# Softmax sums apart from the value products in a fused two-layer block: another bank, another order on TensorE

### What is the reference?

```python
q = jnp.einsum('bsd,hdk->bhsk', query, Wq) / scale
k = jnp.einsum('bsd,hdk->bhsk', key, Wk) / scale
v = jnp.einsum('bsd,hdk->bhsk', value, Wv)
scores = jnp.einsum('bhsk,bhtk->bhst', q, k)
scores = jnp.where(mask[:, None, :, :] == 0, jnp.float32(-1000000000.0), scores)
attn = jax.nn.softmax(scores, axis=-1)
out = jnp.einsum('bhst,bhtk->bhsk', attn, v)
out = jnp.transpose(out, (0, 2, 1, 3)).reshape(query.shape[0], query.shape[1], D)
return out @ Wu + bu

# the whole: x [4, 512, 128], ctx [4, 154, 128]
x = x + tanh(g_xattn[0]) * xattn0(layernorm(x), ctx, ctx, mask)   # the above
x = x + tanh(g_ffn[0])   * moe(layernorm(x))        # 8 experts, top 2, hidden 256
x = x + tanh(g_xattn[1]) * xattn1(layernorm(x), ctx)
x = x + tanh(g_ffn[1])   * fp8_ffn(layernorm(x))
```

### What does the change do?

For the first tile the value products go to bank 7 (which also takes the turned maxima, in other columns) and the sums stay in bank 6. The step `av` is split into `av` (values) and `as` (sums), and TensorE's list places them apart: of the first tile, the sums of units 0 and 1 come where unit 0's values and sums stood, all other sums and all values come in one run behind the scores. `max:1:1` now precedes `sc:1`, and `proj` precedes `cen`. Of the second tile, units 0 and 1 are taken in one run behind `sc:1:3`. VectorE reduces `row:1:2` ahead of the shift `max:1`. The reciprocal of the first tile waits for the sums alone; the scaling waits for the values and for the last turned maxima.

```diff
--- before.py
+++ after.py
@@ -243,8 +243,11 @@
 
             return t.rearrange("p (b r k) -> p b r k", r=ROWS // DK, k=DK)[:, :, r, :]
 
-        def av_place(s):
-            return ps[:, AVB[s], 0:2 * P]
+        def value_place(s):
+            return ps[:, 7, 2 * P:3 * P] if s == 0 else ps[:, AVB[s], 0:P]
+
+        def sum_place(s):
+            return ps[:, AVB[s], P:2 * P]
 
         def down_place(s, e):
 
@@ -276,9 +279,9 @@
             "kdiag_zero dve_step pool_step bias_ready rest_bias_ready score_mm probs_ready")
 
         var_ready, rstd_ready = tile_sems("var_ready rstd_ready")
-        (xn_ready, q_mm, q_hi_set, q_lo_set, q_turned, q_front, q_back, row_mm, max_done, max_tr, q_shifted, av_mm,
+        (xn_ready, q_mm, q_hi_set, q_lo_set, q_turned, q_front, q_back, row_mm, max_done, max_tr, q_shifted, sum_mm, av_mm,
          att_t_ready, y0_mm) = tile_sems(
-            "xn_ready q_mm q_hi_set q_lo_set q_turned q_front q_back row_mm max_done max_tr q_shifted av_mm "
+            "xn_ready q_mm q_hi_set q_lo_set q_turned q_front q_back row_mm max_done max_tr q_shifted sum_mm av_mm "
             "att_t_ready y0_mm")
         (xn1_tr, xhi_ready, xlo_ready, gate_mm, gap_ready, th_ready, up_mm, h_ready, down_mm, added) = tile_sems(
             "xn1_tr xhi_ready xlo_ready gate_mm gap_ready th_ready up_mm h_ready down_mm added")
@@ -299,8 +302,10 @@
             "tensor": listed("""
                 warm:7:9 kx x_t fill:7:2 wq fill:7:2 k_cp fill:7:6 q q:1 vx fill:0:1 rb q_t kc v1 row q_t:1
                 row:0:1 z row:0:2 max row:0:3 sc sc:0:1 row:1
-                av max:0:1 row:1:1 row:1:2 sc:0:2 av:0:1 row:1:3 max:1 sc:0:3 sc:0:4 av:0:2 av:0:3 av:0:4 sc:1
-                sc:1:1 max:1:1 cen proj av:1 sc:1:2 sc:1:3 av:1:1 xn1_t sc:1:4 av:1:2 av:1:3 av:1:4 up up:0:1 wqk
+                as as:0:1 max:0:1 row:1:1 row:1:2 sc:0:2 row:1:3 max:1 sc:0:3 sc:0:4
+                as:0:2 as:0:3 av as:0:4 av:0:1 av:0:2 av:0:3 av:0:4 max:1:1 sc:1 sc:1:1
+                proj cen sc:1:2 sc:1:3 av:1 as:1 av:1:1 as:1:1 xn1_t sc:1:4 av:1:2 as:1:2 av:1:3 as:1:3 av:1:4 as:1:4
+                up up:0:1 wqk
                 proj:1 gate up:0:2 down up:0:3 xn1_t:1 down:0:1 gate:1 up:1 down:0:2 down:0:3 up:1:1 up:1:2 x2_t
                 down:1 s1 up:1:3 down:1:1 down:1:2 down:1:3 p1_t x2_t:1 o1 s1:1 warm:7:4 p1_t:1 warm:7:1 o1:1 xq
                 warm:7:8 xq:1 y1 warm:7:4 y1:1
@@ -308,7 +313,7 @@
             "vector": listed("""
                 norm0 k_lo mask rq k_back k_f k_f:0:1 q_lo k_f:0:2 k_f:0:3 q_lo:1 q_back k_b:0:0 row
                 row:0:1 max vr row:0:2
-                scales row:0:3 row:1 max:0:1 row:1:1 max:1 row:1:2 row:1:3 attn max:1:1 proj norm1 xn1 xn1_t w_fp8
+                scales row:0:3 row:1 max:0:1 row:1:1 row:1:2 max:1 row:1:3 attn max:1:1 proj norm1 xn1 xn1_t w_fp8
                 attn:1 proj:1 norm1:1 gate xn1:1 pick xn1_t:1 down down:0:1 down:0:2 gate:1 down:0:3 pick:1 norm2
                 down:1 s1 down:1:1 down:1:2 down:1:3 norm2:1 p1_t o1 s1:1 norm3 sum:1 p1_r:1 xn3 p1_t:1 peak o1:1 norm3:1
                 xq_e xq_w xn3:1 xq peak:1 xq_e:1 xq_w:1 xq:1 yb x4 yb:1 x4:1
@@ -771,10 +776,14 @@
                                         ).then_inc(s_up_set, 1)
 
             def normalize(s, _):
-                dve.wait_ge(av_mm[s], 1)
-                o = av_place(s)
-                settled(nc.vector.reciprocal(inv_sum[:, s, :], o[:, P:2 * P]))
-                nc.vector.tensor_tensor(att_t[:, s, :], o[:, 0:P], inv_sum[:, s, :], ALU.mult
+                dve.wait_ge(sum_mm[s], 1)
+                if s == 1:
+                    dve.wait_ge(av_mm[s], 1)
+                settled(nc.vector.reciprocal(inv_sum[:, s, :], sum_place(s)))
+                if s == 0:
+                    dve.wait_ge(av_mm[s], 1)
+                    dve.wait_ge(max_tr[ST - 1], NG // 2)
+                nc.vector.tensor_tensor(att_t[:, s, :], value_place(s), inv_sum[:, s, :], ALU.mult
                                         ).then_inc(att_t_ready[s], 1)
 
             def project(s, _):
@@ -1089,31 +1098,45 @@
                                                     skip_group_check=True)
                 last.then_inc(score_mm, 1)
 
+            def by_heads(s, u, o, weights, start, stop):
+
+                for j in range(HG):
+                    r = slice(ROWS * j, ROWS * j + ROWS)
+                    last = nc.tensor.matmul(o[r, :], weights(j), probs[:, s, u, P * j:P * j + P], start=start, stop=stop,
+                                            skip_group_check=True)
+                return last
+
             def weighted_v(s, u):
 
+                pe.wait_ge(probs_ready, UNITS * s + u + 1)
+                if u == 0:
+                    pe.wait_ge(v_ready, 2)
+                    if s == 1:
+                        pe.wait_ge(max_done[s], NG)
+                if s == 0 and u == 0:
+                    pe.wait_ge(q_shifted[1], 1)
+
+                def columns_of(j):
+                    return v_col[:, P * u + ROWS * j:P * u + ROWS * j + ROWS] if u < NG else vrest_col[:, j, :]
+
+                last = by_heads(s, u, value_place(s), columns_of, u == 0, u == NG)
+                if u == NG:
+                    last.then_inc(av_mm[s], 1)
+
+            def summed(s, u):
 
                 pe.wait_ge(probs_ready, UNITS * s + u + 1)
                 if u == 0:
                     pe.wait_ge(v1_copied, 1)
                     pe.wait_ge(v_ready, 2)
-                    if s == 1:
-                        pe.wait_ge(max_done[s], NG)
-                if u == 0:
                     pe.wait_ge(pool_zeros, 2)
-                o = av_place(s)
-                for part in range(2):
-                    for j in range(HG):
-                        r = slice(ROWS * j, ROWS * j + ROWS)
-                        at = P * u + ROWS * j
-                        if u < NG:
-                            v = v_col[:, at:at + ROWS] if part == 0 else one_col[:, ROWS * u:ROWS * u + ROWS]
-                        else:
-                            v = vrest_col[:, j, :] if part == 0 else onerest_col[:, :]
-                        last = nc.tensor.matmul(o[r, P * part:P * part + P], v, probs[:, s, u, P * j:P * j + P],
-                                                start=(u == 0 and part == 0), stop=(u == NG and part == 1),
-                                                skip_group_check=True)
+
+                def columns_of(j):
+                    return one_col[:, ROWS * u:ROWS * u + ROWS] if u < NG else onerest_col[:, :]
+
+                last = by_heads(s, u, sum_place(s), columns_of, u == 0 and s == 0, u == NG)
                 if u == NG:
-                    last.then_inc(av_mm[s], 1)
+                    last.then_inc(sum_mm[s], 1)
 
             def project(s, _):
                 pe.wait_ge(rest_in, 16)
@@ -1245,7 +1268,7 @@
                  "q": queries,
                  "kc": context_features, "cen": centred_weights,
                  "z": context_projections, "v1": second_values, "row": row_scores, "rb": row_masks, "max": turn_max, "sc": scores,
-                 "av": weighted_v, "proj": project, "wqk": query_weights, "xn1_t": turn_xn1,
+                 "av": weighted_v, "as": summed, "proj": project, "wqk": query_weights, "xn1_t": turn_xn1,
                  "gate": gate_logits,
                  "up": up, "down": down, "x2_t": turn_x2, "s1": s1, "p1_t": turn_p1, "o1": o1, "xq": turn_xb,
                  "y1": y1})
```

### Where does the old version spend its time?

One profiled execution on the slowest core, in us unless ns is written; L12 is line 12 of the kernel. 1 busy time (PEld: TensorE's weight loads), 2 busy tenths in 40 slices (PEclk: granted clock), 3 DMA queues, 4 the chain that ended last, 5 costly groups with the idle time before them and its releaser, 6 DMA issues.

```text
span 52.7 us, 1507 instructions; the slowest of 8 cores (51.7 to 52.7 us)
## 1 busy us (share of the span) xinstructions
PE 46.9 (89%) x555; PEld 34.3 (65%) x555; DVE 36.7 (70%) x125; ACT 29.7 (56%) x70; POOL 25.9 (49%) x56
## 2 busy tenths in 40 slices
PE   4999999999999999999999999999999795997400
PEld 2337696856566696666799998999998542633000
DVE  2925689988983577644892788598967867976740
ACT  0760675694997298986998261428196405215300
POOL 4997399619898998445473400000760034263200
PEclk9999999999999999999999999999999999999999
DMA  0396799999610000000000000000000000000011
GB/s 0 71 322 82 191 202 313 297 330 317 267 51 0 0 0 12 6 6 0 12 0 0 0 0 0 0 12 0 0 6 0 0 0 0 0 0 0 0 50 50
DMA packets 1735, 3.42 MB, mean 65 GB/s; under 512 B 192, under 2 KB 1344, under 8 KB 1472
## 3 DMA queue, kind: packets, MB, share of 16 engines
q1 hardware_dynamic: 1440, 3.12, 21.5%
q10 hardware_dynamic: 288, 0.22, 1.3%
HBM read 3.20 MB, written 0.13 MB: 63 GB/s over the span
## 4 chain that ended last, share of the span: by engine, by line
PE 77%; DVE 11%; issue 3%; ACT 2%; POOL 1%; DVEq 0%
PE ps L1176 12%; PE ps L1112 9%; PE ps L1232 8%; PE ps L1043 5%; PE ps L1078 5%; PE ps L1158 4%; PE ps L1046 3%; PE ps L1159 3%; PE ps L1083 3%; PE ps L1160 3%; DVE acc L826 3%; PE ps L1241 2%; DVE x L863 1%; PE ps L1121 1%; PE ps L1087 1%
## 5 line engine op out<-in xcount | busy, mean ns | idle before, releaser
L380 POOL TENSOR_TENSOR rstd<-mv,half_neg 128x1 f32<-128x1 f32 (+1 forms) x7 | 4.1, 583 | 14.7 <-DVE mv L672 14.6
L1232 PE MATMUL ps<-const-float32-0.0 128*128 128x512 bf16 x26 | 8.4, 465 | 0.8 <-PEq L1314 0.8
L1176 PE MATMUL ps<-w_sb,h_sb 128*128 128x128 f32 x64 | 8.4, 279 | 0.0
L1176 PEld LDWEIGHTS ps<-w_sb,h_sb 128*128 128x128 f32 x64 | 7.6, 192 | 0.2 <-issue 0.2
L573 ACT ACTIVATE probs<-ps 128x512 f32<-128x512 f32 x10 | 5.6, 596 | 2.2 <-PE ps L1083 1.9
L754 DVE TENSOR_REDUCE neg_max<-ps 128x4 f16<-128x616 f32 x8 | 6.1, 796 | 0.1
L826 DVE SCALAR_TENSOR_TENSOR acc<-ps,wx,acc 128x128 f32<-128x128 f32 x14 | 4.9, 351 | 1.6 <-PE ps L1176 1.1
L598 ACT ACTIVATE h_sb<-ps 128x512 f32<-128x512 f32 x8 | 4.7, 591 | 2.2 <-PE ps L1160 2.1
L1158 PE MATMUL ps<-xn_hi,w_hi 128*128 128x128 f16 x32 | 5.7, 220 | 0.0
L1159 PE MATMUL ps<-xn_lo,w_hi 128*128 128x128 f16 x32 | 5.7, 219 | 0.0
L1160 PE MATMUL ps<-xn_hi,w_lo 128*128 128x128 f16 x32 | 5.7, 219 | 0.0
(11 more groups left out here) (209 smaller groups left out, 111.2 us busy)
## 6 DMA issues: line engine op xcount, KB each, us to landing
w_sb<-w SPq DMA_DIRECT2D x2, 1024.0 KB, 11.3
rest_sb<-w_rest SPq DMA_DIRECT2D x1, 263.5 KB, 7.2
ctxw_sb<-w_ctx SPq DMA_DIRECT2D x1, 193.0 KB, 6.0
mask_sb<-mask SPq DMA_DIRECT2D x1, 154.0 KB, 4.4
ctx_wk_sb<-ctx_wk ACTq DMA_DIRECT2D x1, 147.5 KB, 3.4
x_sb<-x SPq DMA_DIRECT2D x1, 128.0 KB, 3.2
out<-x SPq DMA_DIRECT2D x2, 64.0 KB, 1.5
wq<-w_q ACTq DMA_DIRECT2D x1, 64.0 KB, 4.6
```

The source lines that it names most:

```text
L1176: last = nc.tensor.matmul(down_place(s, e), h_sb[:, s, 2 * e + c, :], w2_sb[:, 2 * e + c, :], start=(c == 0), stop=(c == 1))
L1232: nc.tensor.matmul(bank(idle), zero.broadcast_to([P, P]), zero.broadcast_to([P, 4 * P]), start=True, stop=True)
```

### How long did it take before?

| | |
|---|---|
| time, median of 3 runs | 54.54 us (54.52 to 54.56) |
| profiled execution, its own time | 54.45 us |
| span in the profile, slowest core | 52.7 us (51.7 to 52.7 over the cores) |
| TensorE busy | 46.9 us, 89%, 555 products |
| VectorE busy | 36.7 us, 70% |
| ScalarE busy | 29.7 us, 56% |
| GpSimd busy | 25.9 us, 49% |
| chain that ended last | PE 77%, DVE 11%, issue 3%, ACT 2%, POOL 1% |
| products of line 1112 (`av`) on that chain | 9% |
| granted clock of TensorE, cores | 0.993 to 1.0 |

### What was expected?

The prediction took TensorE to bound the stretch from row products to projection. Joined groups (0.24 us) and the hidden reciprocal (0.30) made 0.54, less 0.14 for small waits: 0.40 us gained, so 54.14 us, between 53.90 and 54.50.

### Did it help?

The kernel now needs 0.96% less time.

The changed kernel takes 54.06 us (median; 54.02 to 54.18), the kernel before 54.59 us on the same chip: ratio 0.9904, 95% interval 0.9881 to 0.9926, so 0.52 us or 1.0% faster. Some executions run in a slower state of the chip, with a lower granted clock on part of the cores or over 1.5% above the fastest; all medians and ratios here leave them out. The profiled execution took 54.18 us, its span is 52.4 us (slowest core, 51.5 to 52.4).

The account below looks back on a forecast made before the run.

Parts of the forecast that it names:

- TensorE bounds the stretch, and the later stages shift whole: From row products to projection the chain runs on TensorE's products almost without a break; later stages follow TensorE and shift whole.
- The hidden reciprocal, 0.30 us: Before the projection: sums finished earlier hide the 0.96 us reciprocal, saving about 0.12 + 0.18 = 0.30 us.
- Joining the second tile's first two groups of attention products, 0.12 us: Second tile: two groups become one, saving about 0.12 us if its groups cost the same as the first tile's.
- these rows are wanted about as long after the projection as before: Behind the projection: the normalized rows are wanted about as long after it as before; no separate size given.
- Joining the first tile's group of 16 attention products to its long run of 48, 0.12 us: First tile: the isolated group at 16.37 us joins the long run, saving about 0.12 us.
- the last exponential: First tile's long run: the two exponentials, 1.17 us, end within 0.1 us of when the last sums come.
- 0.14 us off for all small waits together: Deduction from the 0.54 us gain for small new waits, leaving 0.40 us.
- The second tile's last row-score products, moved earlier, would not wait for their reduction: Last row products, at about 16.4 us, need a reduction ending at 16.23: no wait, 0.1 us to spare.

### Why was the prediction right, and which terms were off?

The kernel became 0.52 us faster (54.06 us; ratio 0.9904, interval 0.9881 to 0.9926); 54.14 us was forecast, between 53.90 and 54.50. The main cause: the first tile's reciprocal, 0.96 us on VectorE, left the path between the attention products and the projection. With that reciprocal made to wait for the value products again, and nothing else changed, the stretch from the first attention product to the first up product grew from 11.72 to 12.32 us, more than the 12.21 us of the kernel before, and the time from 54.06 to 54.67 us. Whether that needs the second PSUM bank was not tested.

- **TensorE bounds the stretch, and the later stages shift whole: right.** The stretch fell by 0.49 us in the median of the cores, by 0.47 to 0.58 on each, and what follows kept its 26.5 us.
- **The hidden reciprocal, 0.30 us: right, a little small.** The prediction took TensorE's gap of 0.12 us before the projection and the projection's 0.46 against 0.28 us. Both were saved as forecast; from the end of the first tile's products through projection and centring the chain fell from 1.96 to 1.60 us, by 0.36. The rest is products behind and before them that changed their price with their neighbours. The projection now also comes ahead of the centring products; with those two swapped back the stretch is 0.16 us longer.
- **Joining the second tile's first two groups of attention products, 0.12 us: the term was too small.** It was 0.20 us in the chain, and splitting the groups again cost 0.20 us (11.92 us). The prediction counted the group itself (1.14 against 1.01 us) but not the product for the mask right behind it, 0.32 us there and 0.22 elsewhere.
- **What made that join pay was not seen.** The same join in the kernel before gained almost nothing: the median stretch was 12.26 against 12.21 us, and cores alike up to the end of the first tile's products gained 0.03 us. Behind the projection stands a path of 2.5 us over VectorE and GpSimd to the turned normalized rows; TensorE had 2.60 us of products beside it, so 0.11 us at most was to be had. The change also moved the centring from before the projection to behind it, and so kept 2.44 us of work there. The prediction said that these rows are wanted about as long after the projection as before, but did not see that the term for the join hung on it. The order of the two is worth 0.16 us once the reciprocal is hidden.
- **Joining the first tile's group of 16 attention products to its long run of 48, 0.12 us: this step failed.** The first tile's part of the chain became 0.06 us longer, 6.02 against 5.96 us. Its last sums stand close behind each other (units 2 and 3, the values of unit 0, unit 4), and those of units 3 and 4 each need an exponential that is just being made, which takes ScalarE 0.6 us while a group of eight products takes TensorE about 0.22 us. So weight loads waited twice, 0.19 us each by the trace, ahead of value products whose exponentials were already there. With sums and values alternating, the same 64 products took 1.79 instead of 2.00 us and the stretch 11.50 us; that is 0.13 us less than the 1.35 + 0.57 = 1.92 us which the run and the isolated group took before, the saving that was forecast. The prediction looked at the last exponential only and put it within 0.1 us of its sums; it took 0.14 us off for all small waits together, while spreading these sums alone gave 0.21 us back. The Trainium skill, page "TensorE: Matmul & The Clock Gate", section "Step-by-step: what each phase is for", says that weight loads may be pulled ahead but "The MATMULs themselves stay in program order"; the trace agrees, since the values of unit 0, whose exponential was there more than 3 us earlier, started at 18.68 us, behind the sums that waited. Here the weight loads kept that order too: the first one for unit 0's values started at 18.58 us, behind the load that had waited until 18.44.
- **The second tile's last row-score products, moved earlier, would not wait for their reduction: right.** They took 0.28 us for the first pair where 0.37 stood before. VectorE's new order of reductions has no share: with the old one the stretch is 11.72 us.

The terms forecast 0.12 + 0.12 + 0.30 - 0.14 = 0.40 us; the chains show -0.06 + 0.20 + 0.36 = 0.50 us. That the sum came so close is in part luck: the first tile's join missed by 0.18 us, the 0.14 us taken off in general stood in for it, and the two terms that were too small added 0.14 us. Undone one at a time, the early reciprocal, the second tile's join and the projection ahead of the centring cost 0.60, 0.20 and 0.16 us, more in sum than the whole gain: they are prices within the new order, not shares of the gain. With the late reciprocal, for one, TensorE sat idle for 0.47 us before the projection where it had 0.12 us in the kernel before, since the centring stood behind the projection by then.

### What carries over to other kernels?

Where an accumulated result feeds a slow step and another one only the fast step behind it, accumulate them apart and finish the first early: here 0.96 us on another engine vanished behind products that had to run anyway. When runs are joined, compare how fast the run asks for its inputs with how fast they are made, and put products with old inputs between those that need new ones (2.00 against 1.79 us here). Before an engine's work is shortened, measure the path over the other engines that runs beside it: work saved beyond that path only turns into a wait, and an independent product moved from ahead of the path's start to behind it is what makes room.

### What did the runs show of the hardware?

A start behind other work is paid on both sides of a run: 16 attention products alone took 0.57 us against about 0.50 in a run of 32 and 0.45 in one of 48 or 64 (1.79 / 4), and the mask product directly behind took 0.32 instead of 0.22 us. The same two projection products added 0.46 us to the chain behind an idle engine, 0.28 behind score products and 0.24 behind the centring. A reciprocal of 128x128 f32 out of PSUM takes 0.96 us where a multiplication of that shape takes 0.29. The Trainium skill, page "VectorE: DVE Perf Modes", section "First, the fixed hardware budget", says that the reciprocal runs iterative divide operations with a repeat count of 8; the trace does not show the single repeats, only that the whole instruction takes 3.3 times as long as that multiplication.
